# A shared tile's second product moved behind the expert tiles of a mixture-of-experts layer

### What is the reference?

```python
def _mlp(x, w1, b1, w2, b2):
    h = jax.nn.gelu(jnp.einsum('bsd,di->bsi', x, w1) + b1)
    return jnp.einsum('bsi,id->bsd', h, w2) + b2
...
Wd, Wu = down_w[profile_ids], up_w[profile_ids]            # (16, 256, 128), (16, 128, 256)
z = jax.nn.relu(jnp.einsum('bsh,bhk->bsk', hidden, Wd) + bd)
y = hidden + jnp.einsum('bsk,bkh->bsh', z, Wu) + bu
n = (y - mu) * jax.lax.rsqrt(var + EPS) * g + b            # layer norm over 256
...
router_probs = jax.nn.softmax(jnp.einsum('bsd,de->bse', n, gate_w) + gate_b, axis=-1)
expert_values, expert_indices = jax.lax.top_k(router_probs, k=2)   # 8 experts, 2 per token
...
# x: (16, 256, 256) f32; w1 256x1024, w2 1024x256, one shared pair and one for each expert
out = x + n + _mlp(n, sh_w1, sh_b1, sh_w2, sh_b2) + sum over the 2 experts of value * _mlp(n, ew1[e], eb1[e], ew2[e], eb2[e])
```

### Which lines change?

The second product of the last shared tile leaves its place at expert tile 0. Its activations stay in slot 1 of `hh` and `hl` (expert tiles share slot 0 in two halves from here on, and their result rows move to free parts of `xT16`). The shared second matrix, whose place in SBUF the last expert's weights take, is written to a buffer in memory early and loaded back into the first staging buffer once all units are split. Behind the last expert tile TensorE runs the product for the last two blocks (`kept_gemm2`); when the indirect adds have landed, SyncE loads these two blocks of `out`, VectorE adds the product (`kept_rows`), and SyncE stores them again in four parts. Of the weight units that are split among the expert tiles, the steps of the first (unit 4) stand three to seven quarters later, those of the others three quarters later (`BEHIND`).

```diff
--- before.py
+++ after.py
@@ -53,6 +53,7 @@
 EARLY = 4
 PT = 2
 PACE = 6
+BEHIND = 3
 
 
 MIX = 2 * NF - NX - 1
...
 
 def late(n, c, d):
 
-    return [u for u in range(EARLY, NU) if 4 * n + c - PACE * (u - EARLY) == d]
+    return [u for u in range(EARLY + 1, NU) if 4 * n + c - PACE * (u - EARLY) - BEHIND == d]
 
 
...
 
         xs_d = nc.dram_tensor("xs_rows", (ROWS, RH // 2), I32, kind="Internal").ap()
+        kept_d = nc.dram_tensor("kept_w", (P, 2, 2048), F16, kind="Internal").ap()
 
...
             return xT16[:, (0, 0, 2)[n % 3], (n % 3 == 1) * 1024:(n % 3 == 1) * 1024 + 1024].rearrange("p (a t) -> p a t", a=4)
 
         b2f = xT16[:, 1, 0:1024].bitcast(F32).rearrange("p (j d) -> p j d", j=2)
-        hhw = hh[:, 1, 2048:3072].bitcast(F32).rearrange("p (j d) -> p j d", j=2)
-        hlw = hl[:, 1, 2048:3072].bitcast(F32).rearrange("p (j d) -> p j d", j=2)
+        yo = [xT16[:, i, 1024:2048].bitcast(F32).rearrange("p (j d) -> p j d", j=2) for i in (1, 2)]
+        kept_w = stage[:, 0, :].bitcast(F16).rearrange("p (h n) -> p h n", h=2)
 
         def yo_of(n):
-            return (hhw, hlw)[n % 2]
+            return yo[n % 2]
+
+        def kept_y(b, j):
+            return ((U, Z), H[0:2])[b % 2][j][:, 0:D]
+
+        def kept_sum(b):
+            return hf[:, b % 2, :].rearrange("p (j d) -> p j d", j=2), hf[:, 2 + b % 2, :].rearrange("p (j d) -> p j d", j=2)
+
+        def he_of(n, a):
+            return a[:, 0, n % 2 * 2048:(n % 2 + 1) * 2048]
 
...
 
             def store_out(b):
-                sp.wait_ge(v_acc, b + 1)
+                if b < B - 2:
+                    sp.wait_ge(v_acc, b + 1)
+                else:
+                    summed(sp, b)
                 sp.dma_start(out[b].rearrange("(j p) d -> p j d", p=P), acc_of(b)).then_inc(d_out[b // 2 % 6], 16)
 
             def pad(e):
                 r = sp.value_load(etab[0:1, 5 * NX + e:5 * NX + e + 1], min_val=0, max_val=ROWS - TS)
                 sp.dma_start(xs_d[bass.ds(r, TS), :].rearrange("(j p) n -> p j n", p=P), zpad[:, :, :].bitcast(I32)).then_inc(d_pad, 16)
 
-            def load_rows(n):
+            def load_turned(n):
                 if n == 0:
                     scattered(sp)
                     sp.wait_ge(d_pad, 16 * (NE + 1))
...
+                return r, nr
+
...
                 if n >= 6:
                     sp.wait_ge(d_add, 16 * upto(n - 5))
                 sp.dma_start(xgm[:, n % 6, 0:blocks(n), :], xs_d[bass.ds(r, nr), D:RH // 2].bitcast(F32).rearrange("(j p) d -> p j d", p=P)).then_inc(d_me[n % 6], 16)
...
                 sp.dma_start(b2t[:, n % 3, :], b2[bass.ds(e, 1), :].broadcast_to([P, D])).then_inc(d_b2[n % 3], 16)
+
+            def keep_w():
+                sp.wait_ge(v_low, 2)
+                sp.dma_start(kept_d, wsh[:, 1, :, :]).then_inc(d_kept, 16)
+
+            def load_back():
+                sp.wait_ge(v_low, NU)
+                sp.wait_ge(d_kept, 16)
+                sp.dma_start(kept_w, kept_d).then_inc(d_back, 16)
+
+            def add_last():
+                sp.wait_ge(d_add, 16 * upto(NX))
+                sp.wait_ge(ve_lo, 4 * NX)
+                for b in (B - 2, B - 1):
+                    sp.dma_start(kept_sum(b)[0], out[b].rearrange("(j p) d -> p j d", p=P)).then_inc(d_sum[b % 2], 16)
+                for b in (B - 2, B - 1):
+                    for j in range(2):
+                        sp.wait_ge(v_kept, 2 * (b % 2) + j + 1)
+                        sp.dma_start(out[b, j * P:(j + 1) * P, :], kept_sum(b)[1][:, j, :]).then_inc(d_end, 16)
...
                         pad(e)
                 if s == 29:
                     sp.wait_ge(v_etab, 1)
+                    turned = [load_turned(n) for n in range(2)]
                     for n in range(2):
-                        load_rows(n)
+                        load_meta(n, *turned[n])
+                if s == 12:
+                    keep_w()
                 if s == 0:
                     load_x(6)
                     load_x(7)
...
                 store_out(b)
             for n in range(NX + 1):
                 if n + 2 < NX:
-                    load_rows(n + 2)
+                    load_meta(n + 2, *load_turned(n + 2))
+                if n == DONE + 1:
+                    load_back()
                 for c in range(4):
                     for u in late(n, c, -8):
-                        load_stage(u)
-            sp.wait_ge(d_add, 16 * upto(NX))
+                        if u > EARLY + 1:
+                            load_stage(u)
+            add_last()
 
         def gpsimd_program(pool):
...
                 if m == 0 and rank == 4:
                     stored(act)
                 if m == 0 and rank == NE - 1:
-                    act.wait_ge(p_y, B)
+                    act.wait_ge(p_h, 8 * NP)
+                    act.wait_ge(p_y, B - 2)
+                    act.wait_ge(d_kept, 16)
 
             def unit_sums(u):
                 unit_out_free(u)
...
                     gelu_tile(n, c)
                     if c == 2 and n < LAST:
                         first_bias(n)
+                    if n == 1 and c == 3:
+                        unit_sums(EARLY)
+                    if n == 2 and c == 2:
+                        unit_high(EARLY)
                     for u in late(n, c, 5):
-                        if u > EARLY:
-                            unit_high(u)
-                    if n == 1 and c == 3:
-                        unit_high(EARLY)
-                        unit_sums(EARLY + 1)
+                        unit_high(u)
                     for u in late(n, c, 0):
-                        if u != EARLY + 1:
-                            unit_sums(u)
+                        unit_sums(u)
 
         def vector_program(dve):
             own = itertools.count(1)
...
                 if n >= 2:
                     dve.wait_ge(pe_y, n - 1)
                 else:
-                    dve.wait_ge(p_y, B - 2 + 2 * n)
+                    dve.wait_ge(p_y, B - 2)
                 dve.wait_ge(ae_g, 8 * n + 2 * c + 2)
-                dve.tensor_scalar(hh[:, n % 2, dst], hf[:, c, 0:w], pr[:, 9:10], None, ALU.mult).then_inc(v_own, 1)
-                dve.wait_ge(v_own, next(own))
-                dve.scalar_tensor_tensor(hl[:, n % 2, dst], hf[:, c, 0:w], pr[:, 9:10], hh[:, n % 2, dst],
+                dve.tensor_scalar(he_of(n, hh)[:, dst], hf[:, c, 0:w], pr[:, 9:10], None, ALU.mult).then_inc(v_own, 1)
+                dve.wait_ge(v_own, next(own))
+                dve.scalar_tensor_tensor(he_of(n, hl)[:, dst], hf[:, c, 0:w], pr[:, 9:10], he_of(n, hh)[:, dst],
                                          ALU.mult, ALU.subtract).then_inc(ve_lo, 1)
 
             def select(n):
...
+            def kept_rows(b):
+                pr = prm[:, NE, :]
+                total, result = kept_sum(b)
+                dve.wait_ge(d_sum[b % 2], 16)
+                for j in range(2):
+                    dve.wait_ge(p_kept, 2 * (b % 2) + j + 1)
+                    dve.scalar_tensor_tensor(result[:, j, :], kept_y(b, j), pr[:, 10:11], total[:, j, :], ALU.mult, ALU.add).then_inc(v_kept, 1)
+
             for n in range(NX + 1):
                 if n < NX:
                     select(n)
...
-                            if u > EARLY:
-                                unit_low(u)
-                        if n == 1 and c == 3:
+                            unit_low(u)
+                        if n == 2 and c == 3:
                             unit_low(EARLY)
+                        if n == 2 and c == 1:
+                            unit_scale(EARLY)
                         for u in late(n, c, 4):
                             unit_scale(u)
                         if n == 0 and c == 0:
                             shared_rows(B - 3)
-                        if n == 0 and c == 3:
-                            shared_rows(B - 2)
-                            shared_rows(B - 1)
                 if n >= 1 and n != LAST:
                     evacuate(n - 1)
+            for b in (B - 2, B - 1):
+                kept_rows(b)
 
         def tensor_program(pe):
             def unit_bound(u):
...
                         slots[n + 1] = read_slot(n + 1)
+                    if n == 2 and c == 1:
+                        unit_bound(EARLY)
                     for u in late(n, c, 4):
                         unit_bound(u)
+
+            def kept_gemm2(b):
+                pe.wait_ge(d_back, 16)
+                for j in range(2):
+                    i = 2 * (b % 2) + j
+                    for c in range(8):
+                        for n, (hx, h) in enumerate(((hh, 0), (hh, 1), (hl, 0))):
+                            m = pe.matmul(kept_y(b, j), hx[:, 1, c * 512 + i * P:c * 512 + (i + 1) * P],
+                                          kept_w[:, h, c * D:(c + 1) * D], start=c == 0 and n == 0, stop=c == 7 and n == 2)
+                    m.then_inc(p_kept, 1)
 
             def expert_gemm2(n, e):
                 if n < LAST - 1:
...
```

(18 more changed lines are left out.)

### What does the profiler show before the change?

The page is one execution under the profiler, slowest core; times in us unless marked ns, Lnnn a source line. Parts: engine busy times, 40 slices in busy tenths (PEclk is TensorE's granted clock), DMA queues, the critical chain, the costliest instruction groups (busy, mean ns, idle before and its releaser), DMA issues.

```text
span 615.5 us, 16955 instructions
## 1 busy us (share of the span) xinstructions
PE 593.9 (96%) x5119; PEld 483.8 (79%) x5119; DVE 497.7 (81%) x1218; ACT 387.6 (63%) x666; POOL 403.2 (66%) x326
## 2 busy tenths in 40 slices
PE   7889999999999999999999999999999999999993
PEld 3556577676666688888888888888888999999982
DVE  4999869968768848979899898989896777888862
ACT  1686957767877828766676767676764544455440
POOL 4354868988846512467777686857687666666682
PEclk9999999999999999999999999999999999999998
DMA  8998879794667773885747675766534445354322
GB/s 281 308 221 237 188 176 290 157 256 123 148 134 241 241 210 74 128 147 122 142 120 137 133 137 132 122 145 123 92 52 63 69 63 65 54 64 64 46 27 27
DMA packets 119046, 85.52 MB, mean 139 GB/s; under 512 B 71346, under 2 KB 106418, under 8 KB 118962
## 3 DMA queue, kind: packets, MB, share of 16 engines
q1 hardware_dynamic: 100802, 60.64, 41.7%
q0 software_dynamic: 15600, 21.12, 20.7%
q10 hardware_dynamic: 2560, 2.69, 1.4%
HBM read 43.21 MB, written 24.42 MB: 110 GB/s over the span
## 4 chain that ended last, share of the span: by engine, by line
PE 85%; DVE 5%; issue 3%; ACT 3%; DMA 1%; SPq 1%; POOL 1%; ACTq 0%; POOLq 0%; DVEq 0%
PE Y L1565 30%; PE H L1539 30%; PE Y L1454 12%; PE H L1439 10%; PE U L1373 1%; PE Z L1362 1%; ACT hf L710 1%; DMA wreg<-in_gate_b 1%; SPq L370 1%; ACT wreg L646 1%; DVE wreg L924 0%; DMA xT<-wreg 0%; POOL wreg L531 0%; DVE wreg L921 0%; ACT hh L718 0%
## 5 line engine op out<-in xcount | busy, mean ns | idle before, releaser
L780 ACT ACTIVATE hf<-H,prme 128x256 f32<-128x256 f32 (+1 forms) x312 | 149.6, 545 | 94.9 <-issue 79.5
L1539 PE MATMUL H<-xT,wreg 128*128 128x256 f16 (+1 forms) x1872 | 194.2, 263 | 1.3 <-issue 1.3
L1565 PE MATMUL Y<-wreg,hh 128*128 x1136 | 188.4, 273 | 0.7 <-DVE hl L1287 0.5
L1539 PEld LDWEIGHTS H<-xT,wreg 128*128 x1872 | 169.1, 98 | 19.6 <-issue 1.8
L1565 PE MATMUL Y<-wreg,hl 128*128 x568 | 154.8, 273 | 0.0
L1565 PEld LDWEIGHTS Y<-wreg,hh 128*128 128x128 f16 x1136 | 111.1, 98 | 15.7 <-issue 1.6
L1287 DVE SCALAR_TENSOR_TENSOR hl<-hf,prme,hh 128x512 f16<-128x512 f32 (+1 forms) x156 | 117.7, 754 | 5.5
L1285 DVE TENSOR_SCALAR hh<-hf,prme 128x512 f16<-128x512 f32 (+1 forms) x156 | 91.3, 585 | 30.7 <-ACT hf L780 28.3
L611 POOL DMA_INDIRECT out_y<-hl,xgm x38 | 69.1, 1818 | 60.8 <-DVE hl L1314 44.0
L600 POOL TENSOR_SCALAR b2w<-b2t,wsel 128x256 f32<-128x256 f32 x71 | 98.8, 1647 | 15.1 <-DVE wsel L1302 9.6
L1439 PE MATMUL H<-xT,wreg 128*128 128x512 f16 x384 | 88.9, 379 | 3.5 <-ACT hf L710 1.2
(11 more groups left out here) (208 smaller groups left out, 663.2 us busy)
## 6 DMA issues: line engine op xcount, KB each, us to landing
stage<-in_w SPq DMA_DIRECT2D x16, 1024.0 KB, 5.6
b2t<-in_b SPq DMA_DIRECT2D x39, 128.0 KB, 3.4
wreg<-in_wpack SPq DMA_DIRECT2D x16, 256.5 KB, 5.4
wreg<-in_xt SPq DMA_DIRECT2D x16, 256.0 KB, 5.8
wreg<-in_vecs SPq DMA_DIRECT2D x16, 256.0 KB, 5.4
wreg<-wreg POOLq DMA_DIRECT2D x16, 256.0 KB, 6.4
out_y<-wreg SPq DMA_DIRECT2D x16, 256.0 KB, 3.5
wreg<-in_x SPq DMA_DIRECT2D x14, 256.0 KB, 5.6
```

Of the source, the lines that this page charges most:

```text
L780: act.activation(hf[:, c, half * w:(half + 1) * w], H[c][:, half * w:(half + 1) * w], ACT.Gelu_apprx_tanh, bias=pr[:, ch:ch + 1], scale=pr ...
L1539: m = pe.matmul(H[c][:, half * w:(half + 1) * w], we[:, bass.ds(e + h * 2048 + k * 1024 + col, P)], xp[:, a + k, 0:w], start=i == 0, stop= ...
L1565: m = pe.matmul(result(n, j), hx[:, n % 2, c * w + j * P:c * w + (j + 1) * P], we[:, bass.ds(e + 4096 + h * 2048 + c * D, D)], start=c == ...
```

### How fast was the old version?

| what | before |
|---|---|
| time, median of three | 615.98 us |
| profiled execution: its time, its span | 617.21 us, 615.5 us |
| TensorE busy (share of the span) | 593.9 us (96%) |
| VectorE busy | 497.7 us (81%) |
| ScalarE busy | 387.6 us (63%) |
| GpSimd busy | 403.2 us (66%) |
| TensorE busy from 0 to 60 us | 51.52 us |
| TensorE busy from 300 to 400 us | 99.49 us |
| TensorE busy from 600 us to the end at 615.5 us | 5.53 us |
| VectorE busy from 300 to 400 us | 90.14 us |
| chain that ended last, TensorE's share | 85% |

### What did the forecast say?

TensorE was taken to bound the kernel, with long gaps only at its ends. The end chain starts 10.47 us earlier but takes 7.5 us longer: 615.98 - 10.47 + 7.5 = 613.0 us, range 610.3 to 616.2.

### Faster or slower?

New time over old: 0.9942, so faster.

The changed kernel takes 613.45 us (median of 12 runs), beside 616.22 us for the kernel before (12 runs). The ratio is 0.9942, with a 95% interval of 0.9924 to 0.9959: 0.6% faster. One run of the changed kernel, at 620.27 us, counts as slow and is left out of the ratio, which is therefore not that of the two medians. The other eleven spread from 610.45 to 617.61 us, those of the kernel before from 614.49 to 618.28 us. The profiled execution has a span of 612.7 us against 615.5 us.

A forecast was written before the change was run, and what follows sets the result against it.

The forecast's parts named there:

- TensorE's total stays: Whole kernel: the 10.47 us of products leave the shared-expert join and run behind the last expert tile, total unchanged.
- the moved weight units keep ScalarE from standing in front of a staged unit: At the join: the first unit's sums move back, so ScalarE's 9.57 us wait no longer delays the first expert tile's gelus.
- The first step that failed: At the end: the chain behind TensorE starts 10.47 us earlier, but load, sums and last store add 7.5 us.
- TensorE's own end comes earlier than the last pass: At the end: TensorE's end (605.5 us, one sum, one store) precedes that of the path behind the adds.
- The second step that failed: At the join between shared and expert stage: no new wait expected where the 10.47 us product leaves.
- a gain of at most 0.4 us: At the join: at most the 0.4 us gap in front of the moved product is saved.
- The strongest way to slower: Seven later experts' first tiles: TensorE waits for a 2.35 us low half each, 16 us more, 629 us; slower 0.10.

### Why was the prediction right, and where it was wrong on the way?

The predicted 613.0 us stands beside 613.45 us, but two of its steps missed, in opposite directions: the end of the kernel gained 4.4 us more than forecast, and the stage of the expert tiles, which was to lose nothing, became 5.7 us longer. That the two nearly cancelled, and with it that the number is so close, is luck.

What held: TensorE's total stays (the moved product takes 10.6 us before and 10.5 us after), and the product is better placed behind the experts, because the kernel before ended with 10 us in which TensorE was idle. Ninety-six matmuls put behind the kernel before, with nothing else moved, left its time as it was (ratio 1.0000, interval 0.9982 to 1.0018). What also held is that the moved weight units keep ScalarE from standing in front of a staged unit in the first expert tiles. With the units put back to their old places, ScalarE waited 9.22 us there and TensorE 7.45 us, and the change was worth nothing (ratio 0.9999).

The first step that failed: the prediction took the 10 us at the end for the last adds and their landing, so that the load, the sums and the last store (7.5 us) would come on top of nearly all of it, and only 3 us would be gained. The last pass was sized well: from the issue of its loads at 605.07 us to SyncE's last wait at 612.3 us it took 7.2 us. What was mis-sized is the chain in front of it. In the kernel before the adds had landed by 611.0 us, 4.5 us ahead of the end. The span ended at 615.5 us because GpSimd's drain behind its indirect DMAs took 8.64 us and ended at 615.3 us. After the change that drain ends at 609.3 us, beside the kept product, and the last pass needed only the landed adds. The stretch from TensorE's last matmul to the end fell from 10.0 to 2.6 us, a gain of 7.4 us. This is the main cause of the measured outcome. With it goes the statement that TensorE's own end comes earlier than the last pass: VectorE's last sum waited 0.92 us for TensorE.

The second step that failed: no new wait was expected where the product was taken out, and a gain of at most 0.4 us, a gap in front of the product that measures 0.12 us in the chain of waits. The expert stage became 5.7 us longer (383.6 us against 377.9 us without the product). In the kernel before, expert tile 2's rows (tiles are counted from 0) were issued 16 us behind two 1 MB weight loads, landed 5.0 us later, and TensorE waited 1.28 us in front of them. Without the 10.47 us of the product they were issued 5 us behind the weight loads, with three 256 KB stores in between, and TensorE waited 2.06 us for them, with 1.84 us of slower clock behind that. At expert tile 4 it waited 2.66 us for rows that stood in SyncE's program behind another weight load. That load could not go before the fifth weight unit (the first matrix of the second expert) was split, and the change had moved this step back while TensorE came earlier. With both row loads moved ahead in SyncE's program, the expert stage took 378.0 us and the kernel 609.26 us, ratio 0.9848 against 0.9942. Moving either load alone moved the ratio little (0.9948 for tile 2's rows, 0.9927 for tile 4's).

The Trainium skill, "DMA: Bandwidth & Descriptors", section "Queues, rings and completion order", states that each DMA engine takes the descriptors of a ring in order. The traces agree in so far as such row loads, issued 1.1 us behind a 1 MB weight load, landed 6.8 us (weight units put back), 7.3 us (matmuls added to the kernel before) and 8.0 us (kernel before) after their issue, while those issued ahead of the weight loads landed after 3.1 to 3.3 us. The kernel after used its two late loads 8.2 and 8.3 us after their issue. How much of it was the queue and how much the other traffic was not separated.

The strongest way to slower, a wait for a weight's low half at the first tiles of seven experts, did not come about. In the expert stage the profile lists no wait of TensorE for a weight unit, and from 300 to 400 us it was busy for all 100.00 us. The moved units did their harm by another way, once, through SyncE's order: with the units back at their old places tile 4's rows had landed by 255.4 us, and in the kernel after TensorE was ready for them at 258.0 us but began at 260.67 us.

### What carries over to other kernels?

Before work is placed behind the end of a kernel, look at what ends the span: the records behind the last line of the program show each engine's drain, and the one that ran for microseconds here was time that other engines' work had for nothing. When a long piece of work is taken out of the middle, go through every engine's queue that ran beside it, the DMA issuer's too: loads that had been hidden by it, or that stand in order behind a load that waits, can become the new wait. "issue" in a chain of waits, at the first product of a tile, is a reason to look at when that tile's rows were issued, and in which trace their landing is recorded.

### What did the runs show of the hardware?

GpSimd's drain at the end of the program, behind its last indirect DMA, took 8.57 to 8.71 us in all seven profiles, whether TensorE was idle or busy beside it; those of VectorE and ScalarE took 0.52 and 1.05 us. What GpSimd's waits for was not tested. Matmuls beside the indirect adds did not slow them: from the start of GpSimd's drain to SyncE's passing wait it took 4.4 us before (606.6 to 611.0 us) and 4.4 us with the added matmuls (606.9 to 611.3 us).

Idle stretches of 2.06, 3.44 and 3.22 us each cost about 1.8 us more through TensorE's clock, whose granted share fell to 0.50 (1.2 GHz) behind them: 24 matmuls in 4.46 and 4.39 us, 48 in 7.08 us, against 2.62 and 5.24 us. Behind the 2.66 us at tile 4 in the kernel after, though, the granted clock stayed at 1.00 and 48 took 5.51 us, only 0.27 us more. What made the difference was not tested.

A transposing load took SyncE about 1.25 us to issue in many places, one of them 1.1 us behind a 1 MB weight load (1.26 us), but 2.88 us behind the 2 MB of weights and the three stores in the kernel after, and 3.71 us at the same place in another run.
